# Attention steps: VectorE's side work in other steps, value projections in four parts, second scores eight steps behind from step 50 on

## The diff under test

`r` is the step within its frame, `dd` the frame's number plus one, `even`, `odd` and `after` are sequences. The second scores stay six steps behind the first up to head pair 41; steps 48 and 49 make none; from step 50 (pair 42) on they are eight behind, and the loop has 74 steps. Everything that hangs on them (exponentials, weighing, `keep_sums`, `add_sums`, the last normalisation) follows. The value projections go from two steps (9, 10) to four (9 to 12). VectorE's `invert`, `spread`, `row_stats` of one frame stand in other steps, `row_stats` loses its copy of the means, and the gate of sequences 3 to 5 uses bank 7 in place of bank 6. GpSimd's `weigh_sums` moves by one or two steps. Left out here: the places that call `gate_bank(ob)` for the same expression, and the loops of ScalarE and VectorE, where `n - LAG` and `n - LAG - 1` become `shifted_in(n)` and `weighed_in(n)` in the same way.

```diff
@@ -46,9 +46,10 @@
 T2 = 2 * T
 HR = HD + 4
 MROW = 3 * HR
-LAG = 6
+LAG, LATE_LAG = 6, 8
 PAIRS = B * H // 2
-STEPS = 72
+LIGHT = PAIRS - 16
+STEPS = PAIRS + LATE_LAG + 2
 ROW = D + 3
 RING = 4
 EPS = 1e-5
...
@@ -312,6 +312,17 @@
         def place(m):
             return m // 16, m // 8, m % 16 // 8, m % 8
+        def gate_bank(ob):
+            return bank[6] if ob < 3 else bank[7] if ob < B - 2 else bank[1 - ob % 2]
+
+        def shifted_in(n):
+            if n < LIGHT:
+                return n - LAG
+            return n - LATE_LAG if n - LATE_LAG >= LIGHT - LAG else -1
+
+        def weighed_in(n):
+            return shifted_in(n - 1) if n % 2 == 0 and n else -1
+
         block = ctx.enter_context(nc.Block())
...
@@ -551,13 +562,14 @@
                 mm(o, sel_r[:, g, :], prodh[:, :], start=False, stop=False)
                 mm(o, sel_r[:, g, :], prodl[:, :], start=False, stop=True).then_inc(k_ps, 1)
-            def v_rows(dd, i):
-                pe.wait_ge(kl_ok, 4 * dd + 3 + i)
-                for c in range(2):
-                    t0 = T * i + C * c
-                    last = passes(bank[5 + 2 * i][0:C, D * c:D * c + D], lambda d: xth[:, d, t0:t0 + C],
-                                  lambda d: xtl[:, d, t0:t0 + C], lambda d: wvh[:, d, :], lambda d: wvl[:, d, :])
-                last.then_inc(v_ps, 1)
+            def v_rows(dd, i, c):
+                if c == 0:
+                    pe.wait_ge(kl_ok, 4 * dd + 3 + i)
+                t0 = T * i + C * c
+                last = passes(bank[5 + 2 * i][0:C, D * c:D * c + D], lambda d: xth[:, d, t0:t0 + C],
+                              lambda d: xtl[:, d, t0:t0 + C], lambda d: wvh[:, d, :], lambda d: wvl[:, d, :])
+                if c:
+                    last.then_inc(v_ps, 1)
             def out_group(g):
...
@@ -589,15 +601,13 @@
                 if n == 3:
                     last.then_inc(o_ps, 1)
-            def gate_bank(ob):
-                return bank[6] if ob < B - 2 else bank[1 - ob % 2]
-
             def turn_rows(ob):
                 pe.wait_ge(hc_ok, ob + 1)
                 if ob == 1:
                     pe.wait_ge(cra_ok, DUOS)
-                elif ob == 3 or ob == 5:
+                elif 3 <= ob < B - 2:
+                    pe.wait_ge(v_ok, B)
                     pe.wait_ge(lg_ok, ob)
                 for x in range(2):
                     for d in range(DC):
...
@@ -685,18 +695,18 @@
                         q_group(dd, r - 1)
                     elif r in (5, 6, 7, 8):
                         k_group(dd, r - 5)
-                    elif r in (9, 10):
-                        v_rows(dd, r - 9)
+                    elif r in (9, 10, 11, 12):
+                        v_rows(dd, (r - 9) // 2, (r - 9) % 2)
                 odd, even, after = 2 * dd - 5, 2 * dd - 4, 2 * dd - 3
                 if r == 3 and odd > 0:
                     turn_rows(odd)
                 elif r == 4 and odd > 0:
                     gate(odd)
                 if dd > DUOS:
-                    if r in (3, 4):
-                        out_part(even, 2 * r - 6)
-                        out_part(even, 2 * r - 5)
-                    elif r == 7:
+                    if r in (4, 5):
+                        out_part(even, 2 * r - 8)
+                        out_part(even, 2 * r - 7)
+                    elif r == 8:
                         turn_rows(even)
                 elif even >= 0:
                     if r in (5, 6, 7, 8):
...
@@ -722,18 +732,19 @@
             for r in range(16):
                 pieces(0, r)
             for n in range(STEPS):
-                if 0 <= n - LAG < PAIRS:
-                    shifted_scores(n - LAG)
+                if 0 <= shifted_in(n) < PAIRS:
+                    shifted_scores(shifted_in(n))
                 if n % 4 == 0 and 4 <= n <= PAIRS:
                     turn_maxima(n // 4 - 1)
-                if n % 2 == 0 and 0 < n - LAG - 1 < PAIRS:
-                    weigh_values(n - LAG - 1)
+                if 0 < weighed_in(n) < PAIRS:
+                    weigh_values(weighed_in(n))
                 if n < PAIRS:
                     scores(n)
                 pieces(n // 16 + 1, n % 16)
                 if n == STEPS - 4:
                     pe.wait_ge(v_ok, B)
                     pe.wait_ge(h_ok, B - 2)
+                    pe.wait_ge(lg_ok, B - 2)
                     out_group(0)
                 elif n == STEPS - 2:
                     out_group(1)
...
@@ -911,8 +922,8 @@
                         high_q(dd, r - 1)
                     elif r in (5, 6, 7, 8):
                         high_k(dd, r - 5)
-                    elif r in (9, 10):
-                        values(dd, r - 9)
+                    elif r in (10, 12):
+                        values(dd, r // 2 - 5)
                     elif r == 14 and dd + 1 < DUOS:
                         high_x(dd + 1, 0)
                         high_x(dd + 1, 1)
...
@@ -922,9 +933,9 @@
                     copy_rows(2 * dd - 4)
             def later_pieces(dd, r):
-                if r == 2 and dd >= 3:
+                if r == 1 and dd >= 3:
                     centre(2 * dd - 5)
-                elif r == 6 and dd > DUOS:
+                elif r == 7 and dd > DUOS:
                     centre(2 * dd - 4)
                 elif r == 11 and 2 <= dd <= DUOS:
                     centre(2 * dd - 4)
...
@@ -1073,19 +1084,18 @@
                 last.then_inc(st2_ok, 1)
                 dve.wait_ge(st2_ok, ob + 1)
                 for c in range(2):
-                    last = v.bn_aggr(mv2[:, c, :], stats2[:, c, :])
+                    last = v.bn_aggr(mv[:, 2 * ob + c, :], stats2[:, c, :])
                 last.then_inc(mvs_ok, 1)
                 dve.wait_ge(mvs_ok, ob + 1)
                 if ob:
                     dve.wait_ge(hc_ok, ob)
-                v.tensor_scalar(nmean[:, :, 0], mv2[:, :, 0], -1.0, None, ALU.mult).then_inc(mv2_ok, 1)
-                v.tensor_copy(mv[:, 2 * ob:2 * ob + 2, 0], mv2[:, :, 0])
-                v.tensor_scalar(mv[:, 2 * ob:2 * ob + 2, 1], mv2[:, :, 1], EPS, None, ALU.add).then_inc(mv_ok, 1)
+                v.tensor_scalar(nmean[:, :, 0], mv[:, 2 * ob:2 * ob + 2, 0], -1.0, None, ALU.mult).then_inc(mv2_ok, 1)
+                v.tensor_scalar(mv[:, 2 * ob:2 * ob + 2, 1], mv[:, 2 * ob:2 * ob + 2, 1], EPS, None, ALU.add).then_inc(mv_ok, 1)
             def copy_gate(ob):
                 dve.wait_ge(lg_ps, ob + 1)
                 v.tensor_copy(lgraw[:, 2 * ob:2 * ob + 2, :],
-                              (bank[6] if ob < B - 2 else bank[1 - ob % 2])[0:C, 0:2 * E].rearrange("p (x e) -> p x e", x=2)).then_inc(lg_ok, 1)
+                              gate_bank(ob)[0:C, 0:2 * E].rearrange("p (x e) -> p x e", x=2)).then_inc(lg_ok, 1)
             def find_max(m):
...
@@ -1149,31 +1159,30 @@
             def later_pieces(dd, r):
                 odd, even, after = 2 * dd - 5, 2 * dd - 4, 2 * dd - 3
-                if odd > 0:
-                    if r == 0:
-                        add_out(odd)
-                    elif r == 1:
-                        row_stats(odd)
+                if odd > 0 and r == 0:
+                    add_out(odd)
+                    row_stats(odd)
                 if dd > DUOS:
-                    if r == 0:
+                    if r == 2:
                         invert(even)
-                    elif r == 1:
+                    elif r == 3:
                         spread(even)
-                    elif r == 5:
+                    elif r == 6:
                         add_out(even)
                         row_stats(even)
                 elif even >= 0:
-                    if r == 0:
+                    if r == 1:
                         invert(even)
                     elif r == 2:
                         spread(even)
-                    elif r == 8:
-                        invert(after)
                     elif r == 9:
                         add_out(even)
                     elif r == 10:
+                        row_stats(even)
+                    if r == (8 if dd < DUOS else 10):
+                        invert(after)
+                    elif r == 11:
                         spread(after)
-                        row_stats(even)
             low_x(0, 0)
             low_x(0, 1)
...
@@ -1395,16 +1404,16 @@
                 dd, r = n // 16 + 1, n % 16
                 if n % 4 == 0 and 4 <= n <= PAIRS:
                     place_maxima(n // 4 - 1)
-                if n % 8 == 7 and 15 <= n and n // 8 - 1 < B - 1:
-                    add_sums(n // 8 - 1)
+                if weighed_in(n - 1) in range(7, PAIRS - 8, 8):
+                    add_sums(weighed_in(n - 1) // 8)
                 if r == 2 and dd < DUOS:
                     parts_of_products(dd)
                 if dd > DUOS:
-                    if r == 1:
+                    if r == 3:
                         weigh_sums(2 * dd - 4)
                 elif dd >= 2 and r == 3:
```

(13 more changed lines are left out.)

## The program it belongs to

```python
h = concatenate([patches @ W.T + b + pos_embd, txt], axis=1)          # 8 x 164 x 256
n = layernorm(h)
q, k, v = split(n @ Wq.T + bq), split(n @ Wk.T + bk), split(n @ Wv.T + bv)   # 16 heads of 16
cross_kv = cross(k @ Wks.T + bks, v @ Wvs.T + bvs)                    # 3 per head
scores = (einsum(q, k) + einsum(q @ Wqs.T + bqs, cross_kv)) * temp
h = h + (softmax(scores) @ v) @ Wo.T + bo
n = layernorm(h)
gate = softmax(n @ Wg + bg); e = argmax(gate)                         # 8 experts, top 1
h = h + gate[e] * (silu(n @ W1[e] + b1[e]) @ W2[e] + b2[e])
```

## The kernel as it stood

| | before |
|---|---|
| median of 3 runs | 446.31 us (443.07 to 452.72) |
| profiled execution: time, span | 443.51 us, 441.7 us |
| mean granted TensorE clock | 0.846 |
| TensorE busy (matmul) | 351.8 us, 80% |
| VectorE busy | 176.6 us, 40% |
| ScalarE busy | 153.7 us, 35% |
| GpSimd busy | 106.0 us, 24% |
| chain that ended last | PE 67%, DVE 12%, DMA 8%, SP queue 4%, issue 3%, ACT 3%, POOL 1% |

### Its profile

The page is one execution under the profiler, slowest core; times in us unless marked ns, Lnnn a source line. Parts: engine busy times, 40 slices in busy tenths (PEclk is TensorE's granted clock), DMA queues, the critical chain, the costliest instruction groups (busy, mean ns, idle before and its releaser), DMA issues.

```text
span 441.7 us, 7803 instructions
## 1 busy us (share of the span) xinstructions
PE 351.8 (80%) x2682; PEld 284.1 (64%) x2683; DVE 176.6 (40%) x450; ACT 153.7 (35%) x344; POOL 106.0 (24%) x135
## 2 busy tenths in 40 slices
PE   0945916888998999897969785239999999999990
PEld 0734805666776677664535454229999999999980
DVE  0343403654647284736273544821313232323210
ACT  1043331553546364444133225004333333333320
POOL 3030281123323242242221110030223231313010
PEclk9985966995999699966585669558999999999996
DMA  8920291251054104578342203068363535462000
GB/s 219 303 72 2 56 144 30 56 134 43 2 110 99 41 18 120 137 198 251 104 138 70 64 1 125 4 234 290 121 232 129 217 130 222 139 218 110 12 2 0
DMA packets 34505, 50.73 MB, mean 115 GB/s; under 512 B 6279, under 2 KB 28214, under 8 KB 34350
## 3 DMA queue, kind: packets, MB, share of 16 engines
q1 hardware_dynamic: 29820, 45.27, 35.0%
q0 software_dynamic: 3328, 5.09, 4.6%
q10 hardware_dynamic: 1330, 0.02, 0.1%
HBM read 37.15 MB, written 3.72 MB: 93 GB/s over the span
## 4 chain that ended last, share of the span: by engine, by line
PE 67%; DVE 12%; DMA 8%; SPq 4%; issue 3%; ACT 3%; POOL 1%; DVEq 0%; POOLq 0%; ACTq 0%
PE bank L775 15%; PE bank L785 14%; PE bank L501 9%; PE bank L587 8%; PE bank L675 6%; PE bank L656 4%; PE bank L631 4%; DMA qb<-qh 3%; DMA Hs<-in_txt 3%; SPq L369 2%; DVE mx L1093 2%; PE bank L613 2%; DMA hrow<-rows_dram,ids 1%; DVE Rb L1116 1%; SPq L352 1%
## 5 line engine op out<-in xcount | busy, mean ns | idle before, releaser
L1093 DVE TENSOR_REDUCE mx<-bank 82x4 f32<-82x656 f32 x64 | 53.5, 835 | 79.3 <-PE bank L631 79.1
L775 PEld LDWEIGHTS bank<-xt,W1r 128*128 128x128 f32 x576 | 71.3, 196 | 2.7 <-DVE xt L1278 0.9
L977 ACT ACTIVATE ht<-bank,b1c 128x128 f32<-128x128 f32 x144 | 44.8, 363 | 81.0 <-PE bank L775 81.0
L775 PE MATMUL bank<-xt,W1r 128*128 128x128 f32 x576 | 71.6, 279 | 0.5 <-DVE xt L1278 0.5
L785 PE MATMUL bank<-W2s,ht 128*128 x288 | 67.9, 379 | 0.0
L896 ACT ACTIVATE pt<-bank 82x656 f32<-82x656 f32 x64 | 45.4, 709 | 51.3 <-PE bank L656 50.9
L785 PEld LDWEIGHTS bank<-W2s,ht 128*128 128x128 f32 x288 | 52.0, 190 | 5.6
L1423 POOL DMA_INDIRECT out<-Y,ids x18 | 18.3, 1016 | 101.6 <-DVE Y L1300 101.6
L587 PE MATMUL bank<-wo_s,AO 128*82 128x256 f32 x112 | 39.2, 494 | 2.4 <-DVE lgraw L1087 1.3
L631 PE MATMUL bank<-kb,qb 60*82 60x164 f32 x256 | 26.1, 288 | 14.8 <-DMA qb<-qh 11.0
L1295 DVE TENSOR_TENSOR y<-bank,b_s 128x256 f32<-128x256 f32 x18 | 7.6, 424 | 70.1 <-PE bank L785 70.1
(11 more groups left out here) (174 smaller groups left out, 475.5 us busy)
## 6 DMA issues: line engine op xcount, KB each, us to landing
W1r<-in_w SPq DMA_DIRECT2D x36, 512.0 KB, 4.5
W2s<-in_w SPq DMA_DIRECT2D x32, 256.0 KB, 3.5
qb<-qh SPq DMA_DIRECT2D x32, 102.5 KB
kb<-kh SPq DMA_DIRECT2D x24, 102.5 KB
qb<-ql SPq DMA_DIRECT2D x16, 102.5 KB
rows_dram<-Hs SPq DMA_DIRECT2D x8, 160.0 KB
kb<-kl SPq DMA_DIRECT2D x12, 102.5 KB
b_s<-in_b SPq DMA_DIRECT2D x1, 1024.0 KB, 5.2
```

The costliest lines, as they stand in the source:

```text
L775: last = mm(bank[k // 2][:, P * (k % 2):P * (k % 2) + P], W1r[:, c % RING, d, P * k:P * k + P], xt[:, d, :], start=(d == 0), stop=(d == DC ...
L977: fn(ht[:, k, :], bank[k // 2][:, P * (k % 2):P * (k % 2) + P], ACT.Silu, bias=b1c[:, k:k + 1]).then_inc(silu_ok, 1)
L1093: v.tensor_reduce(mx[:, m // 4 % 2, :, :, m % 4].rearrange("q c x -> q x c"), pair01[0:C, :, 0:T2].rearrange("p x (c t) -> p x c t", c=2), ...
```

## Measured

The kernel now needs 3.0% less time.

The kernel after the change takes 431.52 us (median of 4 runs, 430.69 to 435.63); the kernel before, beside it, 448.81 us (443.07 to 452.72). The ratio is 0.9702, 95% interval 0.9658 to 0.9746: 3.0% faster. The profiled execution took 430.69 us, with a span of 428.9 us, against 443.51 and 441.7 us before.

A forecast was written before the change was run, and what follows sets the result against it. TensorE was taken to bound attention, losing time to short waits and the half clock after them. Waits 6 us plus clock 8 less tail 2 made 12 us saved, giving 434 us, range 424 to 446.

The forecast's parts named there:

- a net 4: Forecast's waits and tail together: some 6 us of waits to go, less 2 us for the longer tail.
- The half clock: Between 138 and 250 us: full clock would give back 19 us of about 45; a half counted, 8 to 9 us.
- both places: Half clock behind TensorE's idling in frames with projections (138 to 142 us, around 186 us) and in the last frame.
- Some 6 us of waits: TensorE's waits in attention: 4 of 5.5 us behind maxima and 2 to 3 of 4.5 behind the DMA go.
- The 3.0 us wait of the last frame: In the last frame TensorE waits 3.0 us for a maximum that stands behind VectorE's side work.
- The longer tail: Tail without first scores is two steps longer, estimated to add 2 us on the path.
- VectorE's pile of spreading and statistics: In frames with projections, both in one step while TensorE idles 1.9 us of 138 to 142 us; taken apart.
- the thin steps 11 and 12: Empty steps of a frame, to be filled with value projections; no separate size given.
- The rows of maxima: Three waits over the loop, 4.5 us; two more steps were to remove 2 to 3 us.
- The way to the other side: Steps without second scores and longer tail starve TensorE: 2 to 4 us added, about 449 us; slower 0.04.

## Review

### Why the prediction was right

The main cause of the measured outcome: TensorE starves less, and so it runs more of the loop at 2.4 GHz in place of 1.2 GHz. From the first scores to the routing the loop went from 206.4 to 194.2 us at the same 1572 matmul records; TensorE's busy time fell from 179.2 to 169.9 us and its idle time from 27.2 to 24.3 us. So 9.3 of 12.2 us are the same products done in less time (mean granted clock 0.81 before, 0.86 after), and 2.9 us are idle time. These are one execution of each, but the others agree: over the whole kernel the four executions after had mean clocks of 0.863 to 0.873, and 22 of the kernel before, taken beside the experiments, 0.826 to 0.850. That the clock follows the starving, and not some other part of the change, was shown by adding work: three useless matmuls in each of the six thin steps of the kernel before (the two behind the value projections, in each of three frames) made it 1.4% faster (ratio 0.9863, interval 0.9822 to 0.9905), and the stretch of steps 8 to 48 went from 113.2 to 105.3 us.

The forecast was 434 us, range 424 to 446, faster by 12 us; measured were 431.52 us and a ratio of 0.9702, which is 13 us of the 446.31 us that the forecast started from. That the sum came out so near is in part luck: less idle time went than forecast (2.9 us against a net 4) and more came back by the clock (9.3 against 8). Step by step:

- The half clock was to give back 8 to 9 us, a half of what full clock would bring: the busy time fell by 9.3 us. This term carried the forecast and came near in size, though the half was a guess and its base too low: about 45 us at half clock were read between 138 and 250 us, while the mean clock of 0.76 over these 112 us makes it some 54 us, of which the same working would give 11. It was not right in place: 8.7 us came in steps 8 to 48, where the forecast counted on both places.
- Some 6 us of waits were to go, 4 of the 5.5 us behind maxima and 2 to 3 of the 4.5 us behind the DMA: the waits for the rows of maxima fell by 3.1 us (4.5 to 1.4), those of the transpositions behind maxima only by 2.2 us (5.5 to 3.3), and the first scores' own wait for maxima rose by 1.0 us (3.3 to 4.3). This is the mis-sized term. The 3.0 us wait of the last frame, which the forecast named, is still 2.44 us at step 60: spreading the side work in that frame only moved it, since statistics and reciprocal now stand together in step 58 and the spreading in step 59. A new one of 2.13 us stands at step 50, where residual, statistics and reciprocal now follow each other in steps 48 and 49.
- The longer tail was to cost 2 us: it costs 4.4 us (28.4 to 32.8), of which 3.5 us is TensorE's work moved into it from the last frame. It gives back all but 0.2 us of what the last frame gained, so that the net gain lies in steps 8 to 48: 13.1 us, less 1.1 us that the first eight steps lost.
- Taking VectorE's pile of spreading and statistics apart and filling the thin steps 11 and 12 of each frame was to keep TensorE fed: the value projections' part is shown, that of the pile less firmly. With the value projections back in two parts the kernel took 441.11 us (ratio to before 0.9816), with VectorE's side work back in its old steps in two frames 440.45 us (0.9779), against 0.9702 for the whole; in either profiled execution TensorE idles near step 28 and the clock fell there. The loss by the side work, 0.8 points, is within its uncertainty. The value parts alone brought the kernel before to 442.45 us (0.9856), about half of the gain.
- The rows of maxima got two more steps, priced at 2 to 3 us of waits. With the distance kept at six, and all side work where the change puts it, the kernel took 439.00 us, a ratio of 0.9861 against 0.9702, some 7 us. In its profiled execution last frame and tail took 83.8 us against 76.1, with 4.3 us more idle time and 3.4 us more busy time for the same products, at clocks of 0.65 and 0.71 against 0.68 and 0.78. One wait in it is the short distance's: the rows of step 48, two steps ahead of their use, landed late enough for a wait of 4.12 us. The rest of the change makes that wait worse, since the projections end sooner and the loads of the experts' weights come with them: with the value projections alone in four parts, at distance six, it was 3.93 us, in the kernel before 1.07 us. But that kernel took only 77.1 us for last frame and tail, so the rest of the 7 us may come from side work placed for a distance of eight. No run separates the two.
- The way to the other side, that the two steps without second scores and the longer tail let the clock fall as often as before, did not come, but the last frame and the tail hardly recovered: mean clock 0.68 and 0.78, before 0.61 and 0.79.

In the traces the windows settle at 0.50 or 1.00, with other values where the clock changes within a window, and with the added matmuls in the kernel before the stretch ran at a mean of 1.00. The Trainium skill, TensorE: Matmul & The Clock Gate, Part 1, says that "the default state is throttled, and activity releases the throttle", with 1.2 and 2.4 GHz as its two levels. The traces agree.

What stays open: why nearly the same wait (1.96 and 1.89 us at step 28) was followed by full clock in one kernel's profiled execution and by half clock in another's, although up to step 47 the two differ in one copy of 0.15 us on VectorE alone. So a stretch of one execution carries luck of some 6 us (103.8 and 109.9 us). The part behind step 48 shows as much: with the same instructions it took 74.9 to 82.1 us in the executions of four kernels. The shares of the three parts are not settled either: undone one at a time they lose 1.1 points (value parts), 0.8 (side work) and 1.6 (distance) of the 3.0 that the whole brings, each with an uncertainty of about a point, and the distance's share also holds side work placed for the greater distance.

### What to carry to other kernels

Where TensorE is the bottleneck, look at the granted clock in the windows behind each short wait before pricing the wait: here 2.9 us less idle came with 9.3 us less busy time. Level its work over the steps, and put another engine's side work where TensorE has a queue of its own, since here the lower clock came behind thin steps, and in one of two executions behind a pile alone. When a stretch gets faster, ask which transfers arrive there together now, and give a small transfer that work waits for more steps of distance ahead of bulk loads; but count the work that the distance moves into the tail.

### What the runs showed of the hardware

- The clock fell behind short idle times, but not each time. In the kernel before, TensorE's idle time in the window of 138 to 142 us is 1.9 us, with single waits of 0.82 and 1.26 us, and the clock was at 0.50 right after; with the value projections in four parts a single wait of 1.96 us at the same place was followed by 1.00.
- Adding 9.1 us of matmuls shortened TensorE's own busy time in the stretch of steps 8 to 48 from 105.4 to 102.2 us, at a granted clock of 0.98 in place of 0.86.
- One and the same program moves with the clock from run to run: beside the run with the distance kept at six the kernel before took 443.83 us at a mean clock of 0.850 and 446.72 us at 0.844, beside the run with the value projections alone in four parts 450.92 us at 0.830.
- The rows of maxima, 2.6 KB each, landed 1.6 us after issue at best and 6.1 us at worst in the kernel after, 3.6 us at worst before. The Trainium skill, DMA: Bandwidth & Descriptors, says that each DMA engine takes turns between its queues packet by packet. The runs agree so far that the landing that cost 4.12 us with the distance kept at six fell where the DMA engines had a share of 1.02; they do not show the turns.
